# DLRM tower on one core: dense features brought in transposed, last-block work reordered, and one gathered column of three tiles fetched by SyncE row by row

### Which function is being tuned?

```python
e = jnp.stack([tbl_0[ids[:, 0]], ..., tbl_25[ids[:, 25]]], axis=1)       # 2048 x 26 x 128, f32
combined = jnp.concatenate([dense_features[:, None, :], e], axis=1)     # 27 features of 128
interactions = jnp.einsum('bfd,bgd->bfg', combined, combined)
iu, ju = jnp.triu_indices(27, k=1)
z = jnp.concatenate([dense_features, interactions[:, iu, ju]], axis=1)   # 128 + 351
h = jnp.concatenate([z, r_dense_features], axis=1)                       # 607
h = jnp.maximum(h @ W_top1 + b_top1, 0.0)                                # 512
h = jnp.maximum(h @ W_top2 + b_top2, 0.0)                                # 256
y = h @ W_top3                                                           # 2048 x 1
```

### Which lines change?

The dense features come from the host already transposed (`dense_T`), a block at a time into a buffer of its own; TensorE no longer transposes them, and ScalarE copies them into `X` and makes their high part, earlier in the block than before. `y` has one buffer instead of two, and the small buffer `apart` lies over an ids buffer, whose load waits for it. The loads of the tower's weights all wait for the last table under them. ScalarE copies the second tile's groups out ahead of splitting the weights in block 0, and VectorE splits them later. In the last block the dense products of layer 1 stand between the Grams, and VectorE's folds of both tiles come after the rest of its work.

Beside that, GpSimd leaves out column 24 of tiles 5, 10 and 15. SyncE fetches it, row by row: it loads eight ids at a time into registers and issues one transfer for each, into two buffers of their own. It does 64 rows in each of the first six blocks, 32 ahead of each part of the block's ids loads. TensorE transposes that column from the new buffer.

```diff
@@ -25,14 +25,21 @@
 RAW_PARTS = [(0, 112), (112, ROWS_P)]
 
 
-GROUPS = [[0, 6, 12, 18], [1, 5, 9, 13], [10, 15, 20], [11, 16, 21, 26], [22, 23, 24]]
+GROUPS = [[6, 12, 18], [1, 5, 9, 13], [10, 15, 20], [11, 16, 21, 26], [22, 23, 24]]
 NG = len(GROUPS)
 GATHERED = [col for group in GROUPS for col in group]
 NL = len(GATHERED)
-assert sorted(GATHERED + [1 + f for f in KEPT]) == list(range(FEATS))
+assert sorted([0] + GATHERED + [1 + f for f in KEPT]) == list(range(FEATS))
 
 GROUPS_DVE = [1, 3]
 SLOTS = 3
+
+SP_TILES = [5, 10, 15]
+SP_COL = GROUPS[-1][-1]
+SP_BUFS = 2
+SP_LOAD = 8
+
+SP_ROWS = -(-len(SP_TILES) * TILE // (BLOCKS - 1) // (2 * SP_LOAD)) * 2 * SP_LOAD
 
 RING = 24
 
...
         assert 4 * FIRST * P + 8 * BLOCK <= NL * DIM * 4
 
-        apart = at("apart", [P, ACT_CHUNKS, BLOCK], fp32, y_at)
+        LATE_PAIR = PE_PAIRS + 1
+        apart = at("apart", [P, ACT_CHUNKS, BLOCK], fp32, ids_at + 8 * BLOCK * (LATE_PAIR % ID_BUFS))
 
...
 
+        def fetched_by_sp(t, col):
+            return t in SP_TILES and col == SP_COL
+
+        def rows_gathered(t, g):
+
+            return sum(not fetched_by_sp(u, col) for u in range(t % SLOTS, t + 1, SLOTS) for col in GROUPS[g])
+
         def tile_groups(t, g):
...
         def _(sp):
-            def load_dense(t):
-                sp.dma_start(rows[:, t % SLOTS, 0, :], dense_v[t]).then_inc(s_dense[t % SLOTS], 16)
+            def load_dense(n):
+                sp.dma_start(dense_sb[:, n % 2, :], dense_T_v[n]).then_inc(s_dense[n % 2], 16)
 
             def load_ids(k):
...
                     sp.wait_ge(s_idp, k - ID_BUFS + 1 - PE_PAIRS)
                     load_ids(k)
+
+            def fetch_rows(r0, r1):
+
+                for r in range(r0, min(r1, len(SP_TILES) * TILE), SP_LOAD):
+                    k, p0 = divmod(r, TILE)
+                    t = SP_TILES[k]
+                    if p0 == 0 and k >= SP_BUFS:
+
+                        sp.wait_ge(s_tr, tile_groups(SP_TILES[k - SP_BUFS], NG - 1))
+                    _, picked = nc.values_load_multi_w_load_instructions(
+                        ids_col[:, t * TILE + p0:t * TILE + p0 + SP_LOAD], engines=(mybir.EngineType.SP,),
+                        min_val=0, max_val=tables[SP_COL - 1].shape[0] - 1,
+                        skip_runtime_bounds_check_because="ids are rows of their table")
+                    for p, row in enumerate(picked, p0):
+                        sp.dma_start(sp_rows[p:p + 1, k % SP_BUFS, :],
+                                     tables[SP_COL - 1][bass.ds(row, 1), :]).then_inc(s_sp_rows[k % SP_BUFS], 16)
 
             def load_raw(i):
                 f = KEPT[i]
...
-            sp.wait_ge(s_pick_r, 1)
             load_dense(1)
-            for k in range(PE_PAIRS, PE_PAIRS + ID_BUFS):
-                load_ids(k)
+            load_ids(PE_PAIRS)
             sp.dma_start(w3_sb[:, :], w3).then_inc(s_bias, 16)
             sp.dma_start(b2_sb[:, :], b2).then_inc(s_bias, 16)
-            sp.wait_ge(s_lo, tables_under(w1d_at, 8 * HID1))
+            sp.wait_ge(s_lo, tables_under(w1d_at, WEIGHTS_END - w1d_at))
             sp.dma_start(w1d[:, 0, :], w1[0:P, :]).then_inc(s_w1d, 16)
             sp.dma_start(w1d[:, 1, :], w1[P + PAIR_ROWS:, :]).then_inc(s_w1d, 16)
-            sp.wait_ge(s_lo, tables_under(w1p_at, 4 * NK * HID1))
             for k, (_, n, row) in enumerate(K1):
                 sp.dma_start(w1p[0:n, k, :], w1[P + row:P + row + n, :]).then_inc(s_w, 16)
             sp.dma_start(w1p[BIAS_ROW:BIAS_ROW + 1, NK - 1, :], b1).then_inc(s_w, 16)
-            sp.wait_ge(s_lo, tables_under(w2_at, 4 * M1 * HID2))
             sp.dma_start(w2_raw[:, :, :], w2.rearrange("(m p) n -> p m n", p=P)).then_inc(s_w2, 16)
-            sp.wait_ge(s_idp_pe, PE_PAIRS)
-            load_dense(2)
             for n in range(BLOCKS):
                 pair0, pair1 = first_pair(n), first_pair(n + 1)
+                fetch_rows(n * SP_ROWS, n * SP_ROWS + SP_ROWS // 2)
+                if n == 0:
+                    sp.wait_ge(s_hot_act, NS)
+                    load_ids(LATE_PAIR)
...
                 more_ids(pair0, pair0 + 2)
-                for t in (2 * n, 2 * n + 1):
-                    if t + SLOTS < TILES:
-                        sp.wait_ge(s_tr, tile_groups(t, 0))
-                        load_dense(t + SLOTS)
-                    if t % 2 == 0:
-                        more_ids(pair0 + 2, pair1 - 1)
-                more_ids(max(pair0 + 2, pair1 - 1), pair1)
+                fetch_rows(n * SP_ROWS + SP_ROWS // 2, (n + 1) * SP_ROWS)
+                more_ids(pair0 + 2, pair1)
+                if n + 2 < BLOCKS:
+
+                    sp.wait_ge(s_dT_lo, n + 1)
+                    load_dense(n + 2)
                 if n >= 1:
                     sp.wait_ge(s_y, n)
-                    sp.dma_start(out_v[n - 1], y[:, (n - 1) % 2]).then_inc(s_out[(n - 1) % 2], 16)
+                    sp.dma_start(out_v[n - 1], y[:, :]).then_inc(s_out[(n - 1) % 2], 16)
             sp.wait_ge(s_y, BLOCKS)
-            sp.dma_start(out_v[BLOCKS - 1], y[:, (BLOCKS - 1) % 2]).then_inc(s_out[(BLOCKS - 1) % 2], 16)
+            sp.dma_start(out_v[BLOCKS - 1], y[:, :]).then_inc(s_out[(BLOCKS - 1) % 2], 16)
             for b in range(2):
...
-                                out=rows[:, t % SLOTS, GATHERED.index(col), :], out_offset=None, in_=tables[col - 1],
-                                in_offset=bass.IndirectOffsetOnAxis(ap=idx[:, t, col - 1:col], axis=0),
-                            ).then_inc(s_rows[t % SLOTS][g], 16)
+                        if fetched_by_sp(t, col):
+                            continue
+                        nc.gpsimd.indirect_dma_start(
+                            out=rows[:, t % SLOTS, GATHERED.index(col), :], out_offset=None, in_=tables[col - 1],
+                            in_offset=bass.IndirectOffsetOnAxis(ap=idx[:, t, col - 1:col], axis=0),
+                        ).then_inc(s_rows[t % SLOTS][g], 16)
 
         @block.scalar
         def _(act):
...
                     act.wait_ge(s_gram, UNITS * n)
-                    act.wait_ge(s_dT_lo, n)
                 nc.scalar.copy(X[:, :, 1 + KEPT[j]], selected(j)).then_inc(s_sel_out, 1)
 
             def groups_out(t, *groups):
...
                     group_out(copy, t, g).then_inc(s_tr_act, 1)
 
+            def dense_to_X(n):
+
+                act.wait_ge(s_dense[n % 2], 16 * (n // 2 + 1))
+                nc.scalar.copy(X[:, :, 0], dense_sb[:, n % 2, :])
+
             def dense_T_out(n):
-
-                act.wait_ge(s_tr_act, moved_act(2 * n + 1, 0))
                 if n >= 1:
                     act.wait_ge(s_m1, M1 * n)
-                nc.scalar.copy(dense_T_hi[:, :], X[:, :, 0]).then_inc(s_dT_hi, 1)
+                nc.scalar.copy(dense_T_hi[:, :], dense_sb[:, n % 2, :]).then_inc(s_dT_hi, 1)
 
             def pairs_T_out(n):
                 for k, (_, rows_k, _) in enumerate(K1):
...
+                        if j == 3:
+                            dense_to_X(0)
                         if 3 <= j < 3 + NG:
                             groups_out(0, j - 3)
                     row_numbers(PE_PAIRS)
                     row_numbers(PE_PAIRS + 1)
+                    groups_out(1, 0, 1, 2, 3, 4)
                     split_weights()
-                    groups_out(1, 0, 1, 2, 3, 4)
                     dense_T_out(0)
                 else:
                     row_numbers(pair)
...
                         row_numbers(pair + 2)
+                    dense_to_X(n)
+                    dense_T_out(n)
                     groups_out(2 * n, 2)
...
                     y_out(n - 1)
-                    dense_T_out(n)
             pairs_T_out(BLOCKS - 1)
             for m in range(M1):
...
                 dve.wait_ge(s_dT_hi, n + 1)
-                minus(dense_T_lo[:, :], X[:, :, 0], dense_T_hi[:, :]).then_inc(s_dT_lo, 1)
+                minus(dense_T_lo[:, :], dense_sb[:, n % 2, :], dense_T_hi[:, :]).then_inc(s_dT_lo, 1)
 
             def fold(n, i):
...
                     groups_out(2 * n, 3)
+                masks(n, NS + 1)
+                if n:
+                    dense_T_rest(n)
+                    groups_out(2 * n + 1, 1, 3)
+                masks(n, NS + 2)
                 if n == 0:
                     split_weights()
-                masks(n, NS + 1)
-                if n:
-                    groups_out(2 * n + 1, 1, 3)
-                masks(n, NS + 2)
-                if n == BLOCKS - 1:
-                    for i in range(COLS):
-                        last_fold(0, i)
-                dense_T_rest(n)
+                    dense_T_rest(n)
                 masks(n, NS + 3)
                 masks(n, NS + 4)
-            for i in range(COLS):
-                last_fold(1, i)
+            for t in range(2):
+                for i in range(COLS):
+                    last_fold(t, i)
             pairs_T_rest(BLOCKS - 1)
...
 
             def transposes(t, g):
-                if g == 0:
```

(64 more changed lines are left out.)

### What does the profiler show before the change?

The page is one execution under the profiler, slowest core; times in us unless marked ns, Lnnn a source line. Parts: engine busy times, 40 slices in busy tenths (PEclk is TensorE's granted clock), DMA queues, the critical chain, the costliest instruction groups (busy, mean ns, idle before and its releaser), DMA issues.

```text
span 374.0 us, 14497 instructions
## 1 busy us (share of the span) xinstructions
PE 343.7 (92%) x6276; PEld 312.1 (83%) x6276; DVE 302.1 (81%) x935; ACT 177.6 (48%) x293; POOL 263.8 (71%) x276
## 2 busy tenths in 40 slices
PE   2798869999989999999999999899999999999957
PEld 1797758998789978999789977799789987999746
DVE  1889788997889959998799959899589968994461
ACT  5489882444434542544534542444523543354403
POOL 5888777777777777777777777777777777777200
PEclk9999969999999999999999999999999999999999
DMA  7997653243332433243332433133332332122100
GB/s 160 257 259 195 164 126 80 56 114 85 87 87 58 105 93 90 51 106 94 85 88 59 102 102 83 51 93 93 80 107 57 85 88 80 53 56 53 31 4 0
DMA packets 20391, 34.74 MB, mean 93 GB/s; under 512 B 7651, under 2 KB 10357, under 8 KB 20328
## 3 DMA queue, kind: packets, MB, share of 16 engines
q0 software_dynamic: 8704, 17.84, 21.5%
q1 hardware_dynamic: 11624, 15.98, 14.6%
HBM read 33.79 MB, written 0.01 MB: 90 GB/s over the span
## 4 chain that ended last, share of the span: by engine, by line
PE 76%; SPq 9%; DVE 5%; DMA 3%; ACT 3%; issue 3%; ACTq 0%
PE ps L798 17%; PE ps L744 17%; PE ps L745 15%; PE ps L781 13%; PE ps L766 9%; DVE pairs L641 4%; DMA w1p<-in_b 3%; SPq L332 3%; SPq L313 2%; SPq L338 2%; PE ps L792 2%; PE ps L832 2%; ACT X L387 1%; PE ps L846 1%; DVE pairs L655 1%
## 5 line engine op out<-in xcount | busy, mean ns | idle before, releaser
L379 POOL DMA_INDIRECT rows<-in_tbl,idx x272 | 263.6, 969 | 84.9 <-issue 80.5
L609 DVE TENSOR_SCALAR onehot<-ps 125x256 fp32r<-125x256 f32 x590 | 200.7, 416 | 0.2 <-DVEq L596 0.2
L744 PE MATMUL ps<-onehot,table_hi 125*128 125x256 f32 x608 | 159.4, 298 | 6.0 <-DVE onehot L609 4.2
L745 PE MATMUL ps<-onehot,table_lo 125*128 125x256 f32 x608 | 153.3, 288 | 0.0
L744 PEld LDWEIGHTS ps<-onehot,table_hi 125*128 125x128 f32 x608 | 118.9, 196 | 12.9 <-issue 11.7
L745 PEld LDWEIGHTS ps<-onehot,table_lo 125*128 125x128 f32 x608 | 119.5, 196 | 0.0
L451 ACT COPY X<-ps 128x256 f32<-128x256 f32 x72 | 48.5, 697 | 96.9 <-PE ps L745 64.3
L781 PE MATMUL ps<-X 128*32 128x26 f32 x4096 | 58.6, 195 | 9.0 <-issue 5.9
L781 PEld LDWEIGHTS ps<-X 128*32 128x32 f32 x4096 | 46.3, 111 | 24.3 <-issue 15.2
L570 DVE COPY X<-ps 128x512 f32<-128x512 f32 x28 | 33.5, 1196 | 39.4 <-PE ps L766 39.4
L387 ACT COPY X<-ps 128x384 f32<-128x384 f32 (+1 forms) x52 | 54.6, 1055 | 13.1 <-PE ps L766 12.7
(11 more groups left out here) (60 smaller groups left out, 296.2 us busy)
## 6 DMA issues: line engine op xcount, KB each, us to landing
ids_i<-in_ids_kept SPq DMA_DIRECT2D x31, 250.0 KB
rows<-in_tbl,idx POOLq DMA_INDIRECT x272
raw<-in_tbl SPq DMA_DIRECT2D x7, 448.0 KB
raw<-in_tbl SPq DMA_DIRECT2D x2, 560.0 KB
rows<-in_dense SPq DMA_DIRECT2D x16, 64.0 KB
w1d<-in_w SPq DMA_DIRECT2D x2, 256.0 KB, 10.5
w_raw<-in_w SPq DMA_DIRECT2D x1, 512.0 KB, 14.1
w1p<-in_w SPq DMA_DIRECT2D x2, 246.0 KB
```

Source lines behind the costliest of these rows:

```text
L379: nc.gpsimd.indirect_dma_start(out=rows[:, t % SLOTS, GATHERED.index(col), :], out_offset=None, in_=tables[col - 1], in_offset=bass.Indire ...
L609: nc.vector.tensor_scalar(onehot[0:ROWS_P, q % RING, :], ps[0:ROWS_P, ID_BANKS[i // 2 % 2], half], float(c), None, ALU.is_equal).then_inc( ...
L744: nc.tensor.matmul(selected(j), table_hi[0:ROWS_P, AT[f] + c, :], hot, start=c == 0, stop=False)
L745: nc.tensor.matmul(selected(j), table_lo[0:ROWS_P, AT[f] + c, :], hot, start=False, stop=c == last_c).then_inc(s_used, 1)
```

### How fast was the old version?

| | us |
|---|---|
| median of 3 runs | 377.49 |
| the runs | 375.5 to 379.32 |
| the profiled execution's own time | 375.78 |
| its span in the trace | 374.0 |
| TensorE (PE) busy | 343.7 |
| VectorE (DVE) busy | 302.1 |
| GpSimd (POOL) busy | 263.8 |
| ScalarE (ACT) busy | 177.6 |

### What did the forecast say?

TensorE and GpSimd, side by side without slack, were taken to bound the middle. Transposes 1.8 us plus block 0 2 us made 3.8, with 0.7 of small waits 4.5 us saved, giving 373.0 us, range 367 to 384.

### What happened to the run time?

The kernel now needs 22.7% more time.

The kernel after takes 463.55 us, the median of four runs (462.59 to 464.13), against 378.33 us for the kernel before, the median of four. The ratio is 1.227, with a 95% interval of 1.221 to 1.233: 85 us slower.

What follows compares the result with a forecast made beforehand.

Steps and rivals of the forecast that it cites:

- the cost of a row: SyncE's single-row transfers: 0.24 us or more each to issue; at 0.3 us a row, a half of 32 takes 10 us.
- the price of a delay: Late ids in both halves of six blocks: twelve delays at 1 us each, bringing the time to 385 us.
- way to a slower kernel: On SyncE, rows cost 0.6 us and more, 32 take 20 us, ids and masks come late: 385 us.
- the slack of 6.8 us a wait: SyncE waits for ScalarE 28 times, 6.8 us on average, so ids loads behind 32 rows keep their time.
- GpSimd's relief: GpSimd loses three gathers, 3.8 us, which makes room for TensorE's saving.
- The other parts: TensorE's transposes 1.8 us and block 0 about 2 us: 3.8 us saved; nothing counted for the last block.
- small waits: Perhaps 0.7 us more saved, bringing the sum to 4.5 us; no place in the kernel given.
- The 16 dense transposes: TensorE loses them; four cost 0.44 us in the chain, so 1.8 us saved in all.
- Block 0: About 2 us saved, an estimate, since the second tile's groups are copied out ahead of the weights.
- the dense products: Last block: free under VectorE's 3.24 us folding; among Grams cost up to 1.4 us or fill 2.15 us gap; counted nothing.

### Why was the prediction wrong?

**The main cause.** SyncE loads the mask ids, the row numbers from which the lookup masks are made, in the same order of instructions as it fetches the rows. A row took it 0.68 us, so 32 rows stood 22 us in front of ids loads that ScalarE, VectorE and TensorE needed. ScalarE waited 129.8 us for them. With every row fetch left on SyncE, but the ids loads issued by ScalarE, the time fell from 463.6 to 383.2 us (the middle of 382.2 and 384.1 us; 386.1 us is the median of all four executions): 80 of the 85 us (77 by that median) came from the ids loads standing behind the rows.

**The step that failed: the cost of a row.** The prediction took the 0.24 us of an issue on the timeline as a floor and reckoned with 0.3 us a row, 10 us for 32 rows. The issue did take 0.23 us. Not in that row of the timeline were the register work between two issues, which puts them 0.41 us apart, and the two register loads for eight ids, 1.1 and 0.9 us, or 0.27 us a row. The prediction named the register loads and put no time on them. With constant row numbers in place of ids from registers 32 rows took 9.46 us, 0.30 us each, and the kernel 386.9 us: 0.3 us was the price of a transfer with a constant address. The Trainium skill, in "Runtime: NRT & Kernel Launch", section "Instruction fetch mechanics", gives some 200 ns for each register that is loaded; by that eight ids would take 1.6 us, an estimate. This trace has 0.89 us for the eight ids, and 1.1 us more for the load ahead of it, and the measurement decides.

**The second step that failed, and the larger one: the price of a delay.** The prediction's way to a slower kernel was rows of 0.6 us and more with late ids, which is what happened, but it put 1 us on each of twelve delays and came to 385 us, itself above the top of the stated range. So the right cost of a row alone would have left the forecast 78 us short. The 85 us are 7 us for each of the twelve batches of 32 rows, and one wait of ScalarE was 18.4 us long. Two things were missing in that price. A block's 64 rows take at least 44 us, more than the 42.4 us of the block itself, so SyncE never catches up; the slack of 6.8 us a wait, which the prediction read from SyncE's waits, is a buffer used up once. And there are two ids buffers: where a third load is due, SyncE waits until the pair just loaded has landed (5.2 us) and been used (0.7 us), and only then starts the next rows. The kernel after has four such groups of loads between its rows, each 6.1 to 6.2 us long. The Trainium skill says, in "DMA: Bandwidth & Descriptors", section "Anatomy of one DMA — SWDGE (gpsimd) path", that a wait on a semaphore happens on the sequencer that issues the DMA, before it is sent. The trace agrees: the third load of such a group goes out at 64.78 us, right after ScalarE's use of the pair before it (64.06 to 64.76), and the next register load starts at 65.08. Half the loss came before the first output (142.6 us against 98.8), where a batch stood ahead of the second pair of ids in block 0 and two more ahead of the next loads. With each ids load put ahead of 16 rows the first output came at 98.9 us, but the kernel still took 442.8 us, since a load came every 12.8 us and was needed every 9.4. With a third of the rows, 16 in a batch and 32 in a block, it took 382.9 us in one run.

**GpSimd's relief.** The three gathers less, 3.8 us, gained nothing that showed: with constant row numbers, where SyncE was quick and GpSimd was relieved, the kernel took 386.9 us, against 380.3 us with all gathers on GpSimd. Half of the 6.7 us between them lies in the six middle blocks, which took 255.1 us in place of 251.7; how the transfers cost it was not isolated. No kernel with rows on SyncE was faster than the one without them.

**The other parts.** The prediction gave them 3.8 us, and 4.5 with small waits; without row fetches the kernel was 2.5 us slower than before. The 16 dense transposes saved were forecast at 1.8 us; in the middle, six blocks took 3.1 to 3.8 us less in three runs with few or no rows on SyncE (251.2 to 251.9 against 255.0 us), at least as much as that, and what of it is the transposes was not isolated. Block 0, forecast to give 2 us, gave none: in the two runs without row fetches the first output came 2.3 and 4.7 us later than before, and loading the second pair of ids early again left the kernel at 380.7 us. The profiles show where the start goes. ScalarE now copies the second tile's groups ahead of the weights, and the gathers of that tile land at 54.2 us only (in the run with the early ids). So VectorE waits for the high part of the weights until 56.5 us even with the early ids, and until 57.4 us with the late ones; it waited until 47.8 us before. Behind that stand its own part of the weights and 16 masks, and the first folding starts at 66.7 and 67.5 us against 64.7, which is 2.0 of the 2.3 us and 2.8 of the 4.7. With all row fetches left in but each ids load put first, VectorE got the weights at 54.7 us, folded at 64.9 and the first output came at 98.9 us, as early as before. So the order that was forecast to give 2 us is the likely cause of the later start; no run put it back alone, and it stays not shown.

In the last block the prediction saw that the dense products were free under VectorE's folding and cost up to 1.4 us among the Grams (12 at 0.12 us), or fill part of a gap, and then counted nothing. They took 2.2 us there, 0.18 us each, and the gap stayed at 1.90 of 2.15 us; in the run with the early ids it shrank to 0.70 us, and the net cost was 0.9 us. And TensorE, now without work during the folding, went from full clock (1.00) to half (0.50, 1.2 GHz), at which the transposes behind it took 1.64 instead of 0.92 us and layer 1 4.97 instead of 4.54. "TensorE: Matmul & The Clock Gate" of the Trainium skill, section "What's actually happening", has the array at 1.2 GHz after idling and at 2.4 GHz when busy; this trace agrees. Together, with the 2.2 us, that is 3.4 of the 3.7 us by which the last stage grew in the run without rows.

### What carries over to other kernels?

Work that is put on a queue with idle time has to be priced per item with all that the queue does for it, register loads and address work included, and then twice: as a batch, against the slack of what stands behind it, and as a sum per block, against the block's time. If something that other engines wait for stands in the same order of instructions, give it another engine's queue before giving the queue more work. Here even that only undid the harm: with the ids loads on ScalarE the kernel took 383.2 us, against 380.3 us without the rows. And small products that fill a wait are worth leaving there: the twelve under the folding cost nothing, and the clock stood at 1.00 with them and at 0.50 without.

### What did the runs show of the hardware?

- A transfer of one 512-byte row with its number in a register took SyncE 0.41 us from issue to issue, with a constant address 0.30 us. The issue itself shows as 0.23 us (median) with the register and 0.25 us with the constant, so the duration of an issue on the timeline says little of what a transfer costs. Loading eight ids into registers took two register loads, 1.1 and 0.9 us, and up to 4.3 and 3.0 us.
- The two register loads behind the issue of a mask ids load took longer than others: 1.52 and 1.26 us at 65.08 and 3.64 and 1.34 us at 111.63, against 1.11 and 0.88 us at 71.33.
- With the 384 small transfers of constant rows the kernel took 6.7 us more than without them (386.9 against 380.3 us), though GpSimd was spared three gathers.
- With TensorE busy for 32.2 of 50 us the granted clock fell to 0.80, and its matmuls, fewer than before, were busy 359.5 us in the whole kernel against 343.7, at a mean granted clock of 0.90 against 0.99.
